# Prologue of a two-layer graph kernel rearranged, and the keys of the edge rows cast by ScalarE

### What is the reference?

```python
# layer 0: attention-weighted messages, summed by receiver, then a GRU cell
att = sigmoid(xs @ W_att[:d] + xd @ W_att[d:] + b_att)      # xs = x[src], xd = x[dst]
messages = (xs @ W_msg + b_msg) * att
aggregated = segment_sum(messages, dst)
h_new = GRU(aggregated, x; W_ih, b_ih, W_hh, b_hh)
x = layernorm(x + gamma * (h_new - mean) * rsqrt(var + eps) + beta)
# layer 1: edge features summed by receiver and by sender
agg_in, agg_out = segment_sum(edge_attr, dst), segment_sum(edge_attr, src)
x = layernorm(x + x @ W_node.T + agg_in @ W_in.T + agg_out @ W_out.T + glob @ W_glob.T + bias)
```

### What does the change do?

- The message blocks get their bias by a one-row product into the same bank on TensorE, and ScalarE copies the banks to the table (before, VectorE added the bias on the way out). The groups are of three blocks, 17 in all; the first ranks (`RANK_FIRST = 3`) follow group 3 and the pointers (`POINTERS_BEHIND = 9`) group 9.
- The row b of the first three panels is made by a product with the broadcast attention weights and copied straight to the ring.
- The first quad's places are found before the pointers' arithmetic.
- ScalarE casts the keys: 0 to 8 (`KEYS_BEFORE = 9`) before the loop or its second panel, the rest at set units of the loop and of the GRU, each after a wait for the slot's former scatters. It also zeroes `acc_in`.
- One sum of edge rows instead of four is done ahead of the loop; the check of edges out of reach (`left_d`) moves ahead of the GRU.
- The first fetches of edge indices are issued in the middle of chunk 1 instead of ahead of it.

```diff
-        for c in range(SUMS_BEFORE, NC):
-            n = -(-73 * (c - SUMS_BEFORE) // 20)
+        for c in range(1, NC):
+            n = max(c - 1, -(-73 * (c - SUMS_BEFORE) // 20))
...
+        for c in range(KEYS_BEFORE, NC):
+            n = (353 * c - 2200) // 100
+            if n < NUNITS:
+                keys_at.setdefault(n, []).append(c)
+            else:
+                keys_late.setdefault(2 * sum(map(len, keys_late.values())) + 1, []).append(c)
...
         @block.gpsimd
-            nc.gpsimd.memset(acc_in[:], 0.0).then_inc(acc_in_zero, 1)
...
-            def key(c):
-                s = c % EA
-                if c >= EA:
-                    pool.wait_ge(scattered[s], 16 * TPC * (c // EA))
-                nc.gpsimd.tensor_copy(ea[:, s, :, P], low[:, c]).then_inc(key_made, 1)
...
-                if c + EA - 2 < NC and c >= 1:
-                    key(c + EA - 2)
-                if c == 1:
-                    pool.wait_ge(pointers_made, 1)
-                    for g in range(2):
-                        fetch(g)
...
                 for j in range(TPC):
+                    if c == 1 and j == 4:
+                        pool.wait_ge(pointers_made, 1)
+                        for g in range(2):
+                            fetch(g)
...
         @block.scalar
+            def key(c):
+                s = c % EA
+                if c >= EA:
+                    act.wait_ge(scattered[s], 16 * TPC * (c // EA))
+                nc.scalar.activation(ea[:, s, :, P], low[:, c], ACT.Copy).then_inc(key_made, 1)
+
             def sigmoids(u, m):
-                if m == 0:
-                    act.wait_ge(b_loaded[u % B_RING], 16 * (u // B_RING + 1))
+                if m == 0 and u >= B_RING:
+                    act.wait_ge(b_loaded[u % B_RING], 16 * (u // B_RING))
...
+            act.wait_ge(zero_made, 1)
+            nc.scalar.activation(acc_in[:].rearrange("p (b f) -> p b f", f=P), zero[:, :, 0:P].to_broadcast([P, NPAD // P, P]), ACT.Copy
+                                 ).then_inc(acc_in_zero, 1)
+            act.wait_ge(low_made, 1)
+            act.wait_ge(pads_zero, 1)
+            for c in range(EA):
+                key(c)
+
+            act.wait_ge(y_ps, 1)
+            nc.scalar.activation(b_ring[:].rearrange("p r n -> p (r n)"), b_first_bank, ACT.Copy).then_inc(y_kept, 1)
+            act.wait_ge(table_zero, 1)
+            for g in range(Y_GROUPS):
+                b, n, wide = y_groups(g)[0], len(y_groups(g)), width(y_groups(g)[-1])
+                act.wait_ge(y_ps, g + 2)
+                nc.scalar.activation(table[0:wide, b:b + n], y_bank[(g + 1) % 2][0:wide, 0:n], ACT.Copy).then_inc(y_kept, 1)
             act.wait_ge(b_turned, 1)
             nc.scalar.activation(b_rows[0:NB], b_bank, ACT.Copy).then_inc(b_kept, 1)
-            act.wait_ge(b_stored, 16)
-            for first in range(B_RING):
-                load_b(first)
...
+            key(EA)
+            key(EA + 1)
             for m in range(NPARTS):
                 sigmoids(0, m)
-            act.wait_ge(start_done, 1)
+            for c in range(EA + 2, KEYS_BEFORE):
+                key(c)
...
                 if uu >= 1 and m < NPARTS and uu + 1 < PANELS:
                     act.wait_ge(part_summed, NPARTS * (uu - 1) + m + 1)
                     sigmoids(uu + 1, m)
+                for c in keys_at.get(n, []):
+                    key(c)
...
         @block.vector
             for k in range(0, WINDOWS_MOST, 8):
                 v.max_index(pos_u[:, k:k + 8], col[0:NC, k:k + 8], t_rows)
+            find_place(0)
...
             v.tensor_tensor(hi_of, hi_of, pos_f.unsqueeze(2).to_broadcast([NC, WINDOWS_MOST, NGROUPS]), ALU.mult).then_inc(ends_made, 1)
-            find_place(0)
...
-            for g in range(Y_GROUPS):
-                keep_y(g)
...
         @block.tensor
-            rank(0, 0)
-            pe.wait_ge(ends_made, 1)
-            for k in range(WINDOWS_MOST):
-                last = mm(pointers_bank, lo_of[:, k], hi_of[:, k], start=(k == 0), stop=(k == WINDOWS_MOST - 1))
-            last.then_inc(pointers_ps, 1)
+            mm(b_first_bank, w_msg_sb[:, P + 1:P + 2].to_broadcast([P, P]), xT_first[:, 0:B_RING * PN], start=True, stop=True).then_inc(y_ps, 1)
             for g in range(Y_GROUPS):
...
+                if g >= 1:
+                    pe.wait_ge(y_kept, g)
...
+                mm(bank, ones[0:1, 0:wide], b_msg_sb[0:1].unsqueeze(1).to_broadcast([1, n, ROW]), start=True, stop=False)
+                for k in range(n):
+                    last = mm(bank[:, k], xT_first[:, (b + k) * P:(b + k) * P + wide], w_msg_sb[:], start=False, stop=(k == n - 1))
                 last.then_inc(y_ps, 1)
+                if g == RANK_FIRST:
+                    rank(0, 0)
+                if g == POINTERS_BEHIND:
+                    pe.wait_ge(ends_made, 1)
+                    for k in range(WINDOWS_MOST):
+                        last = mm(pointers_bank, lo_of[:, k], hi_of[:, k], start=(k == 0), stop=(k == WINDOWS_MOST - 1))
+                    last.then_inc(pointers_ps, 1)
                     rank(1, 0)
...
-            for c in range(SUMS_BEFORE):
-                sum_in(c)
             count(0)
+            sum_in(0)
```

More of the change, by code:

```diff
@@ L64 @@
 SUMS_BEFORE = 4
+KEYS_BEFORE = 9
+RANK_FIRST = 3
+POINTERS_BEHIND = 9
 GROUPS_FIRST = 2
@@ L230, in gnn_two_layers @@
         src_t = start[:, 4 * CHUNK:4 * CHUNK + NC * TPC].bitcast(U32).rearrange("p (c j) -> p c j", j=TPC)
-        left_d = start[:, 5 * CHUNK:5 * CHUNK + NC * TPC].rearrange("p (c j) -> p c j", j=TPC)
+        left_d = ranks_all[:, 0:NC * TPC].rearrange("p (c j) -> p c j", j=TPC)
         hot_c = hot[0:NC].rearrange("c s j f -> c s (j f)")
@@ L319, in gnn_two_layers @@
         turned_q, turned_lo = ps[:, 6, 2 * P:3 * P], ps[:, 6, 3 * P:4 * P]
+        b_first_bank = ps[:, 0, 0:B_RING * PN]
         b_bank = ps[0:NB, 7, P:2 * P]
@@ L382, in gnn_two_layers @@
         fetch_before = {max(3, round(8.3 * (g - 2.2))): g for g in range(FETCHES, NGROUPS)}
+        keys_at, keys_late = {}, {}
+        for c in range(KEYS_BEFORE, NC):
[4 more added lines that the diff above has]
+                keys_late.setdefault(2 * sum(map(len, keys_late.values())) + 1, []).append(c)
         ZERO_PIECES = -(-NB * REST_TILES // ZERO_ROWS)
@@ L444, in _ @@
             sp.dma_start(b_dram.rearrange("(h l) -> h l", l=P), b_rows[:]).then_inc(b_stored, 16)
-            sp.wait_ge(y_kept, Y_GROUPS)
+            sp.wait_ge(y_kept, Y_GROUPS + 1)
             sp.dma_start(messages[0:(NB - 1) * P].rearrange("(b p) f -> p b f", p=P), table[:, 0:NB - 1]).then_inc(y_stored, 16)
@@ L594, in load_b @@
                 r = u % B_RING
-                if u >= B_RING:
-                    act.wait_ge(sigma_made, NPARTS * (u - B_RING + 1))
+                act.wait_ge(sigma_made, NPARTS * (u - B_RING + 1))
+                if u == B_RING:
+                    act.wait_ge(b_stored, 16)
                 act.dma_start(b_ring[:, r], b_dram[u * PN:(u + 1) * PN].rearrange("(o n) -> o n", o=1).to_broadcast([P, PN])
@@ L623, in store_early @@
                 act.dma_start(early_dram[:, 2 * k * P:2 * (k + 1) * P], early_ring[:]).then_inc(early_stored, 16)
+            act.wait_ge(zero_made, 1)
[12 more added lines that the diff above has]
+                nc.scalar.activation(table[0:wide, b:b + n], y_bank[(g + 1) % 2][0:wide, 0:n], ACT.Copy).then_inc(y_kept, 1)
             act.wait_ge(b_turned, 1)
             nc.scalar.activation(b_rows[0:NB], b_bank, ACT.Copy).then_inc(b_kept, 1)
-            act.wait_ge(b_stored, 16)
-            for first in range(B_RING):
-                load_b(first)
-            act.wait_ge(y_kept, Y_GROUPS)
-            act.wait_ge(y_ps, Y_GROUPS)
+            act.wait_ge(y_kept, Y_GROUPS + 1)
+            key(EA)
+            key(EA + 1)
             for m in range(NPARTS):
                 sigmoids(0, m)
-            act.wait_ge(start_done, 1)
+            for c in range(EA + 2, KEYS_BEFORE):
+                key(c)
             act.wait_ge(pointers_ps, 1)
@@ L691, in _ @@
                     gru_gates(t + 1, first_gru)
+                for c in keys_late.get(t, []):
+                    key(c)
                 if e < 2 * PAIRS and e % 2 == 1:
@@ L938, in _ @@
                                    ).then_inc(pos_step, 1)
+            find_onehot(1)
             dve.wait_ge(pointers_ps, 1)
@@ L943, in _ @@
             v.tensor_copy(numbers, col[:, 0:P]).then_inc(numbers_made, 1)
[L944 to L954, removed]
-            for g in range(Y_GROUPS):
-                keep_y(g)
[L957 to L966, removed]
+            find_place(1)
             dve.wait_ge(pointers_ps, 1)
@@ L1048, in _ @@
             dve.wait_ge(numbers_made, 1)
-            dve.wait_ge(b_kept, 1)
             dve.wait_ge(pos_step, 7)
             find_group(0)
-            for c in range(SUMS_BEFORE):
-                find_in(c)
-                if c >= 1:
-                    add_in(c - 1)
```

(33 more changed lines are left out.)

### What did one profiled run look like?

The page is one execution under the profiler, slowest core; times in us unless marked ns, Lnnn a source line. Parts: engine busy times, 40 slices in busy tenths (PEclk is TensorE's granted clock), DMA queues, the critical chain, the costliest instruction groups (busy, mean ns, idle before and its releaser), DMA issues.

```text
span 1450.7 us, 28788 instructions
## 1 busy us (share of the span) xinstructions
PE 1299.7 (90%) x10377; PEld 1220.9 (84%) x10377; DVE 1233.3 (85%) x2305; ACT 768.2 (53%) x2442; POOL 963.6 (66%) x964
## 2 busy tenths in 40 slices
PE   2688999999899999989899999899997999689996
PEld 2667888998888989988798999889997999589996
DVE  9669889999999999999899988898881777568886
ACT  0085776777677767767576666666630222201223
POOL 2777877887778887777788887877777777000000
PEclk9958999999999999999999999999999999799998
DMA  6298565556656544333335454554558775576772
GB/s 188 78 229 201 142 146 144 144 138 145 164 143 155 142 107 128 111 101 102 97 99 159 129 166 134 153 157 132 173 158 300 216 212 154 201 242 217 235 241 76
DMA packets 259078, 230.61 MB, mean 159 GB/s; under 512 B 21597, under 2 KB 227043, under 8 KB 258291
## 3 DMA queue, kind: packets, MB, share of 16 engines
q1 hardware_dynamic: 188356, 125.50, 31.0%
q0 software_dynamic: 27264, 57.60, 12.9%
q10 hardware_dynamic: 43310, 45.61, 11.6%
HBM read 136.32 MB, written 92.30 MB: 158 GB/s over the span
## 4 chain that ended last, share of the span: by engine, by line
POOL 37%; PE 37%; issue 12%; DVE 7%; DMA 3%; ACT 2%; SPq 2%; DVEq 0%; POOLq 0%; ACTq 0%
POOL by_src L550 35%; PE ps L1427 9%; PE ps L1515 7%; PE ps L1404 6%; PE ps L1323 4%; PE ps L1416 2%; DMA ea_all<-by_src 2%; POOL ea_all L526 2%; PE ps L1461 2%; PE ps L1462 1%; ACT panels L581 1%; SPq L447 1%; PE ps L1366 1%; DMA ea_all<-in_edge_attr 1%; PE ps L1537 1%
## 5 line engine op out<-in xcount | busy, mean ns | idle before, releaser
L550 POOL DMA_INDIRECT by_src<-ea_all,scatter_all x832 | 899.0, 1080 | 259.1 <-issue 239.0
L581 ACT ACTIVATE panels<-b_ring,table_all 128x140 f32<-128x140 f32 x2205 | 682.0, 397 | 300.6 <-PE ps L1427 300.5
L1427 PE MATMUL ps<-panels,table_all 128*128 128x140 f32 x4410 | 587.9, 288 | 14.2 <-ACT agg_ring L591 14.2
L1427 PEld LDWEIGHTS ps<-panels,table_all 128*128 128x128 f32 x4410 | 554.9, 194 | 21.9 <-issue 19.8
L1022 DVE TENSOR_TENSOR panels<-panels,ps 128x980 f32<-128x980 f32 x315 | 365.5, 1169 | 57.9 <-PE ps L1416 29.1
L1009 DVE TENSOR_TENSOR hots_all<-tab_all 128x984 bf16<-128x984 bf16 (+1 forms) x632 | 303.1, 541 | 0.0
L1416 PE MATMUL ps<-hots_all 128*128 128x245 bf16 x1260 | 189.5, 275 | 37.5 <-DVE panels L1022 36.9
L1323 PE MATMUL ps<-hot_all,ea_all 128*128 128x72 f32 x1664 | 211.7, 283 | 10.5 <-DVE acc_in L1045 9.0
L1323 PEld LDWEIGHTS ps<-hot_all,ea_all 128*128 128x128 f32 x1664 | 205.1, 201 | 18.5 <-issue 15.7
L1416 PEld LDWEIGHTS ps<-hots_all 128*128 128x128 bf16 x1260 | 121.4, 100 | 60.5 <-issue 46.9
L1404 PE MATMUL ps<-hot_all,ea_all 128*128 128x128 f32 x768 | 94.6, 276 | 0.0
(11 more groups left out here) (210 smaller groups left out, 1031.0 us busy)
## 6 DMA issues: line engine op xcount, KB each, us to landing
ea_all<-in_edge_attr SPq DMA_DIRECT2D x104, 512.0 KB, 4.7
ea_all<-by_src ACTq DMA_DIRECT2D x48, 528.0 KB
ea_all<-by_src SPq DMA_DIRECT2D x24, 1056.0 KB, 5.1
by_src<-zero SPq DMA_DIRECT2D x42, 528.0 KB
by_src<-ea_all,scatter_all POOLq DMA_INDIRECT x832
ea_all<-by_src SPq DMA_DIRECT2D x12, 792.0 KB, 4.8
messages<-table_all SPq DMA_DIRECT2D x1, 3168.0 KB
b_ring<-b_dram ACTq DMA_DIRECT2D x45, 70.0 KB
```

Of the source, the lines that this page charges most:

```text
L550: pool.indirect_dma_start(by_src if c >= LATE_CHUNK else by_src[0:BASE + REST], bass.IndirectOffsetOnAxis(ap=scatter_all[:, c, j:j + 1], a ...
L581: last = nc.scalar.activation(panel[u % 2][:, h], b_ring[:, u % B_RING], ACT.Sigmoid, bias=table[:, h, P:P + 1])
L1427: last = mm(agg_bank, table[:, h, 0:P], panel[uu % 2][:, h], start=(h == 0 and uu + 1 < EARLY_PANEL), stop=(h == NB - 1))
```

### How long did it take before?

| | |
|---|---|
| median of 3 runs | 1456.44 us (1453.41 to 1467.4) |
| the profiled execution | 1452.5 us, span 1450.7 us |
| PE, DVE busy | 90%, 85% |
| ACT, POOL busy | 53%, 66% |
| first scatter starts | 36.99 us |
| b row kept (L626) | 66.17 us |
| first sigmoid starts (L581) | 76.27 us |
| first weighing of a panel (L1022) | 92.91 us |
| last key cast (L526) | 1195.3 us |

### What did the forecast say?

POOL's scatters mostly bound the stretch to about 790 us, PE the loop after; scatter 512 at 781 against 752 us holds the loop about 29 us, less 5 and 3: +21 us, forecast 1476 us, range 1445 to 1495.

### Faster or slower?

The edit cost 2.5% of the run time.

The changed kernel takes 1496.33 us (1493.01 to 1499.55, 4 runs) against 1458.8 us before: ratio 1.0251, 95% interval 1.0194 to 1.0309. The change makes the kernel slower by 37.5 us. Its profiled execution took 1496.3 us, with a span of 1494.5 us.

What follows compares the result with a forecast made beforehand.

Steps and rivals of the forecast that it cites:

- the wait of ScalarE: Panel loop: ScalarE waits, in order with its sigmoids, for chunk c-5 to be scattered before casting key c; loop held about 29 us.
- the prologue: Ahead of the loop: ranks before pointers, sigmoids without b's store and load; scattering some 6 us, loop some 16 us sooner.
- ScalarE waits for scatters in order with its sigmoids, at a unit of the loop where they aren't there yet.: Panel loop: key c cast at unit 3.53c-22, sum only at 3.65(c-4); key 68 at unit 218 needs 512 scatters.
- the coupling: Panel loop tied to POOL's scatters by ScalarE's casts: about 29 us behind, less 5 and 3 us, so +21 us.
- Messages complete near 59 us, sigmoids from 60 us, the loop 16 us sooner.: Prologue: messages near 59 instead of 65.6 us, sigmoids near 60 instead of 76.27 without b's store and load; loop 16 sooner.
- Scattering starts 6 us sooner.: Prologue on POOL: the first ranks are placed before the pointers, so scattering starts some 6 us sooner.
- The loop stands 8 us ahead of the scatters (5 us of slack, 3 us of less contention), and the 512th scatter ends at 781 us.: Loop at unit 218: scatter 512 at 781 instead of 799 us, POOL 18 us sooner; slack and contention reduce the 29 us.
- The gain from the casts alone: POOL in the loop: keys leaving it save 0.2 us a chunk, some 12 us by chunk 60.
- TensorE can't win it back.: Loop from 790 us: PE bounds it, busy 297.21 of 313 us, so the lost time can't be won back.
- The other side: the held sigmoids hide in their lead.: Loop: held sigmoids hide or POOL speeds up more, 14 us earlier start stays: 1442 us; faster by over 1% given 0.20.

### Why was the prediction wrong in size?

The forecast was 1476 us, slower, in a range from 1445 to 1495 us; the kernel took 1496.33 us (before: 1458.8 us), 1.3 us above the range's upper end. The direction and the wait of ScalarE held. The step that failed is the prologue: it was forecast to bring the loop some 16 us sooner and brought it 10 us later. The forecast had no term for the 17 bias products that the change puts between the messages.

- *ScalarE waits for scatters in order with its sigmoids, at a unit of the loop where they aren't there yet.* Right, and by the medians the larger cause. The edge rows go through the kernel in chunks. Key c (the column that ScalarE now casts into chunk c) stands at unit 3.53c-22 of the loop and needs chunk c-5 scattered, while the scatters get there later. In the changed kernel ScalarE waited 43.3 us for scatters; by 801 us it had 516 scatters and 220 units, before 219 units were done by 755 us. With only the casts moved to ScalarE, in the kernel before, the loss was 23.2 us (forecast for the coupling: 21 us with a prologue that helps). Setting the casts about one unit ahead of the chunk's sum instead took 27.9 us off the changed kernel, with the same casts, and the wait fell to 0.6 us. The Trainium skill, "TensorE: Matmul & The Clock Gate", in "Architectural detail: the array is 16× 32×32, not 1× 128×128", calls the queue of ScalarE strict FIFO. By that, the sigmoids behind a waiting cast can't pass it; the trace agrees: between 450 and 790 us, where 39.7 of the 43.3 us lie, VectorE waited 26.8 us for sigmoids, against 5.6 us before.
- *Messages complete near 59 us, sigmoids from 60 us, the loop 16 us sooner.* This step failed. The row b, which ScalarE copies behind the last message, was kept at 86.1 us (66.2 before), the sigmoids began at 87.9 us and the loop 10 us later than before. The forecast gave the 59 us without a sum and named no time for the bias products. A group of three blocks took 3.23 us. Half of that is the bias product (1.68 us), and all of it ran at the slow rate: 428 ns for a block product that took 276 ns before. With the bias product over all 128 rows b was kept at 59.3 us, the sigmoids began at 61.9 us and the loop 16.1 us sooner than before, and the kernel took 1474.76 us, 21.6 us less than the changed kernel.
- *Scattering starts 6 us sooner.* Failed by the same cause: the ranks, which the first scatter needs, wait behind four message groups and start at 31.0 us, so the first scatter came at 37.5 us (37.0 before). With the bias product over all rows it came at 31.1 us. The slow messages then held GpSimd twice more, 8.05 us for the pointers and 9.84 us for the load of chunk 5, so that chunk 5 was scattered 17.3 us late. With the casts put back on GpSimd, so that only the prologue's part of the change is left, the kernel was 14.7 us slower than before.
- *The loop stands 8 us ahead of the scatters (5 us of slack, 3 us of less contention), and the 512th scatter ends at 781 us.* The time of 1474.76 us with full rows lies near the forecast, partly by luck. That run's scatters (first row) and weighings (second row), from the start to 772 us:

```profile
0.00:772.00 772.00, 558.54 (x512) 0.93 0.57 140
...
0.00:772.00 772.00, 251.95 (x218) 0.93 0.57 140
```

  Scatter 512 was there 9 us sooner than forecast, and the loop stood right at it, without the lead of 8 us; the two errors cancel. Why the scatters gained more than forecast stays open. The gain from the casts alone was sized well: with only the casts moved, the 512th scatter ended 13.2 us sooner than before, forecast 12 us.
- *TensorE can't win it back.* Right. The loop's last weighing started 46.5 us later than before (1134.2 against 1087.7 us) and the span ended 43.8 us later: what the loop lost, the end lost.
- *The other side: the held sigmoids hide in their lead.* It didn't come, since the casts catch up with the scatters. In the kernel before, 50 units and 106 scatters ran between 600 and 755 us; from these counts, an estimate is 10.9 us for the 3.53 units from key to key and 11.7 us for the 8 scatters of a chunk. In the changed kernel only 3.6 of the 43.3 us of waits lie before 450 us.

So the main cause of the measured 37.5 us is the early place of the casts in ScalarE's order: 23.2 us (interval 12 to 28). The second is the later prologue, which ran at the slow rate with the one-row products in it: 14.7 us (interval 8 to 24). With both repaired, the bias product over 128 rows and the casts set later, the kernel took 1443.37 us, 15.2 us less than before the change.

### What carries over to other kernels?

A small task moved to an engine that has time to spare brings its waits with it: ask which event it needs, where that event stands in the time of its new neighbours, and place it by the measured pace of the slower chain, not by that of the loop. When work is added between products on TensorE, the whole stage has to be timed again, not the added work alone. Two small repairs turned 1496 us into 1443 us, so a rearrangement is judged part by part, not by its sum.

### What was not expected of the hardware?

Products with a single row between full ones went with the slow rate of TensorE for as long as they were there. In the changed kernel TensorE was busy without a pause in the four stretches from 18 to 82 us; the columns are us, and busy us with instructions for PE, PEld, DVE, ACT and POOL, then the recorded clock, DMA share and GB/s:

```profile
18.00:34.00 16.00, 16.00 (x47) 9.16 (x46) 9.56 (x21) 2.52 (x5) 0.00 (x0) 1.00 0.41 102
34.00:50.00 16.00, 16.00 (x42) 9.40 (x40) 12.14 (x31) 2.50 (x5) 10.35 (x8) 1.00 0.09 31
50.00:66.00 16.00, 16.00 (x70) 13.28 (x68) 2.02 (x4) 0.50 (x1) 6.12 (x8) 1.00 0.08 25
66.00:82.00 16.00, 16.00 (x41) 9.40 (x40) 5.05 (x18) 2.50 (x5) 12.28 (x13) 1.00 0.18 54
```

These rows give the clock as 1.00 (2.4 GHz), but the first change of the clock in this trace is a rise to 1.00 at 133.6 us, so nothing is on record for it there. The block products took 428 ns, against a median of 276 ns in the kernel before, in the run without the bias product and in the one with full rows. Which level that is, a stretch of the kernel before shows, where the clock is on record as 0.50:

```profile
59.60:62.80 3.20, 3.20 (x17) 3.20 (x16) 1.64 (x3) 0.00 (x0) 2.55 (x4) 0.50 0.13 42
...
L1366 PE MATMUL ps<-w_msg_sb,panels x14: 424/424/424, 59.6 to 62.5; 128*128 128x132 f32 x14
```

The same block product takes 424 ns there, so the durations of the changed kernel are those of the lower level, 1.2 GHz. Early in the program a product's duration is the better witness. TensorE had been idle for 3.56 us ahead of that stretch; in the changed kernel it ran at the lower level without a pause. With 128 rows in the bias products, 86 of the 98 records of the block products ran with 1.00 on record, at 276 ns. The Trainium skill, "TensorE: Matmul & The Clock Gate", in "🔬 Part 1: The HAM clock gate (the "warmup" mystery)", says that activity releases the throttle. By that, 64 us without a pause would run fast; the trace doesn't agree, and the measurement decides. Only one row and 128 rows were compared, and why the single row goes with the lower level wasn't shown.
